# When GpSimd fetches the sorted rows of an expert pass: all at once, or four tiles ahead of TensorE

### What is the reference?

```python
def ffn(x):                                   # top-1 of 8 experts, D = 128, F = 512
    prob = softmax(x @ Wg.T)
    top1 = argmax(prob); p = prob[top1]
    y = 0
    for e in range(8):
        ye = gelu(x @ W1[e].T + b1[e]) @ W2[e].T + b2[e]
        y = y + where(top1 == e, ye * p, 0)
    return y

x = x + 0.5 * ffn(layernorm(x))
x = x + attention(layernorm(x))
x = x + 0.5 * ffn(layernorm(x))
```

### What was edited?

From the fifth tile on, GpSimd waits before it fetches tile t until TensorE has transposed tile t - 4 of the same pass. Nothing else is changed.

```diff
 RING = 4
+
+AHEAD = 4
 NS = NT + E - 1
...
                 pool.wait_ge(s_src, r + 1)
                 pool.wait_ge(s_xnd, 2 * 16 * NB * (r + 1))
                 for t in range(NT):
+                    if t >= AHEAD:
+
+                        pool.wait_ge(s_px, r * NT + t - AHEAD + 1)
                     pool.indirect_dma_start(XS[:, t, :], None, rows_d,
                                             bass.IndirectOffsetOnAxis(source[:, t:t + 1], 0))\
                         .then_inc(s_xl[t], 16)
```

### What does the profiler show before the change?

The page is one execution under the profiler, slowest core; times in us unless marked ns, Lnnn a source line. Parts: engine busy times, 40 slices in busy tenths (PEclk is TensorE's granted clock), DMA queues, the critical chain, the costliest instruction groups (busy, mean ns, idle before and its releaser), DMA issues.

```text
span 455.0 us, 8174 instructions
## 1 busy us (share of the span) xinstructions
PE 324.5 (71%) x2332; PEld 200.8 (44%) x2332; DVE 310.7 (68%) x667; ACT 297.0 (65%) x862; POOL 140.0 (31%) x222
## 2 busy tenths in 40 slices
PE   6434799918577535788878598868889863359993
PEld 6424799914133211222323223233343652359993
DVE  4740344339779979999799999989897457024431
ACT  2711455622899998999899889996676471135552
POOL 5277214420044470025010250105310107710453
PEclk9998799976679755875878778698996755669998
DMA  8574255431377999003000030002100754424540
GB/s 263 190 246 131 81 138 161 130 111 66 114 197 202 217 227 180 1 1 94 0 1 2 0 94 0 2 0 68 29 0 1 226 186 139 131 85 125 168 153 23
DMA packets 37992, 47.60 MB, mean 105 GB/s; under 512 B 4288, under 2 KB 26816, under 8 KB 37696
## 3 DMA queue, kind: packets, MB, share of 16 engines
q1 hardware_dynamic: 33616, 36.20, 29.9%
q0 software_dynamic: 2560, 6.30, 4.3%
q10 hardware_dynamic: 1776, 4.60, 2.9%
HBM read 24.02 MB, written 6.29 MB: 67 GB/s over the span
## 4 chain that ended last, share of the span: by engine, by line
PE 35%; DVE 20%; ACT 17%; issue 13%; DMA 6%; SPq 3%; another core or an unknown queue 3%; POOL 1%; DVEq 0%; POOLq 0%; ACTq 0%
PE PS L1380 10%; PE PS L1390 8%; ACT R L847 7%; DVE R L1188 6%; ACT R L855 4%; PE PS L1519 3%; DVE R L1173 3%; ACT CL L847 3%; DVE CL L1173 2%; PE PS L1322 2%; DMA R<-rows_d,R 2%; SPq L449 2%; PE PS L1501 2%; PE PS L1313 2%
## 5 line engine op out<-in xcount | busy, mean ns | idle before, releaser
L1188 DVE TENSOR_TENSOR R<-PS,MB 128x1024 int32<-128x1024 int32 (+1 forms) x96 | 98.1, 1036 | 12.3 <-PE PS L1501 12.0
L742 ACT ACTIVATE R<-PS,R 128x128 f32<-128x128 f32 x184 | 52.4, 368 | 77.0 <-PE PS L1380 32.8
L855 ACT ACTIVATE R<-R 128x1024 f32<-128x1024 f32 x64 | 80.1, 1261 | 10.6 <-DVE R L1188 10.6
L847 ACT ACTIVATE R<-R 128x384 f32<-128x384 f32 (+2 forms) x192 | 77.1, 408 | 6.9 <-DVE R L1173 6.9
L1380 PE MATMUL PS<-R 128*128 (+1 forms) x368 | 56.8, 302 | 23.4 <-issue 12.6
L1486 PE MATMUL PS<-R 64*128 64x512 bf16 (+3 forms) x256 | 40.9, 373 | 31.2 <-DVE CL L1173 15.4
L1519 PE MATMUL PS<-R,V 128*32 128x256 f32 (+3 forms) x512 | 59.5, 554 | 5.1 <-ACT R L855 5.0
L1380 PEld LDWEIGHTS PS<-R 128*128 128x128 f32 x368 | 49.7, 210 | 26.4 <-issue 24.4
L1173 DVE SCALAR_TENSOR_TENSOR R<-PS,MA 128x1024 f32<-128x1024 f32 x64 | 59.7, 949 | 0.9 <-PE PS L1486 0.7
L1390 PE MATMUL PS<-R 128*128 (+1 forms) x368 | 50.7, 282 | 0.7 <-ACT R L742 0.7
L1501 PE MATMUL PS<-QPS,R 64*128 64x512 bf16 (+3 forms) x256 | 38.8, 353 | 13.8 <-DVE R L1173 8.9
(11 more groups left out here) (162 smaller groups left out, 454.9 us busy)
## 6 DMA issues: line engine op xcount, KB each, us to landing
R<-w SPq DMA_DIRECT2D x38, 258.0 KB
R<-R SPq DMA_DIRECT2D x32, 128.0 KB, 2.4
R<-R SPq DMA_DIRECT2D x16, 256.0 KB, 8.0
QPS<-R SPq DMA_DIRECT2D x32, 128.0 KB, 2.6
R<-w ACTq DMA_DIRECT2D x8, 258.0 KB
rows_d<-X SPq DMA_DIRECT2D x8, 256.0 KB, 3.8
R<-w ACTq DMA_DIRECT2D x1, 2048.0 KB, 8.5
rows_d<-R SPq DMA_DIRECT2D x8, 256.0 KB, 2.5
```

What stands on the lines that cost most here:

```text
L742: last = act.activation(HT[:, k % 2, c * P:(c + 1) * P], PS[:, k % 2, c * P:(c + 1) * P], ACT.Gelu, bias=W1[:, k, F + c:F + c + 1])
L847: act.activation(e, e, ACT.Exp, scale=SCALE, accum_out=aggf[:, ds(s + (2 * i + par) * STEPS, 1)])\
L855: act.activation(w, w, ACT.Ln, bias=1.0, scale=1.0).then_inc(s_ln, 1)
L1188: dve.tensor_tensor(weights(v)[:, :, at:at + n].bitcast(i32), PS[:, SLOTS[slot(b_fill(v, g))], 0:n].bitcast(i32), spread(mask, 1, 2), ALU. ...
```

### How long did it take before?

| | |
|---|---|
| median of three runs | 454.05 us (451.23 to 454.23) |
| the profiled execution | 456.81 us, span 455.0 us |
| TensorE, VectorE, ScalarE, GpSimd busy | 71%, 68%, 65%, 31% of the span |
| chain that ended last | PE 35%, DVE 20%, ACT 17%, issue 13%, DMA 6%, another core or an unknown queue 3% |
| 40 to 46 us (first expert pass) | TensorE, VectorE and ScalarE busy 0.00 us, GpSimd 4.78 us; granted clock 0.65, DMA engines busy 0.35 |
| 52 to 58 us (first expert pass) | TensorE busy 6.00 us, VectorE 2.65 us, ScalarE 2.96 us, GpSimd 0.00 us; granted clock 0.99, DMA engines busy 0.38 |

### Faster or slower?

New time over old: 0.9614, so faster.

The changed kernel takes 437.12 us (median of four runs, 434.77 to 437.52) against 454.14 us before (median of four runs, 451.23 to 457.11). The ratio is 0.9614, 95% interval 0.9543 to 0.9685: faster by 17.0 us. The profiled execution took 437.52 us, span 435.7 us. The profiled execution of before lay 2.7 us above its median, so the two traces differ by 19.3 us.

What follows compares the result with a forecast made beforehand. The prediction took an early stop in both expert passes, read as GpSimd's unbroken row of fetches holding up other engines, as the bound; 22 us gained, about 1 us lost to new waits: 454 - 21 = 433 us, range 427 to 447 us.

Steps and rivals of the forecast that it cites:

- The stops vanish and give 22 us: Early in both expert passes: without the stops the first pass gains about 9.8 us, the second 12.1 us, together 22 us.
- The slow slot behind each stop: TensorE's slot pair behind each stop takes 2.07 us against 1.06 us later: up to 1 us more gained per pass.
- About 1 us goes to new waits: Loss set against the gain in the changed kernel: about 1 us for new waits.
- the scatters would start late and catch up: First pass: scatters start some 9 us late, catch up by 0.75 us each, and the last leaves nearly on time.
- after the first seven or so: Early in both passes: the unbroken row of GpSimd fetches holds up the other engines after about seven fetches.
- should land in time: Fetches from the fifth tile on: one issued four slots, some 8 us, ahead should arrive in time.

### Why was the prediction right in direction and range, and what was mis-sized?

**The cause.** The kernel before lost the time to an unbroken row of GpSimd's indirect DMAs. While sixteen of them left one behind the other, 1.25 us apart, VectorE and ScalarE were held at waits for 11.8 and 12.6 us in the first expert pass, and TensorE, which needs VectorE's copy, stood still behind them. Timelines of TensorE, VectorE and ScalarE in the kernel before:

```profile
34.51 1.14 PE L1359 MATMUL PS<-R 128*128 128x69 bf16 x16
...
46.82 0.23 DVE L1062 TENSOR_REDUCE scoef<-PS 128x23 f32<-128x69 f32 x1 [11.77 <-remote]
...
48.32 1.14 ACT L742 ACTIVATE R<-PS,R 128x128 f32<-128x128 f32 x4 [12.64 <-remote]
```

VectorE's step needs only the sums that TensorE had ready at 35.65 us, and starts at 46.82 us, 1.3 us behind the end of the last fetch (45.54 us). The change spreads the row, and TensorE's third slot starts at 38.10 instead of 48.81 us. Four facts bear it out. With the fetches spread by GpSimd fills instead, and no tie to TensorE, the third slot started at 38.85 us. With as many bytes fetched by plain DMAs of SyncE in a denser row (sixteen in 8.2 us, the rows unsorted), there was no stop at all, and the kernel took 423.94 us. With an eighth of the bytes in the same unbroken row, the stop stayed, and the kernel took 455.15 us. And rows of scatters, which move data the other way, brought stops of their own, which went when the scatters were spaced.

**"The stops vanish and give 22 us": right, a little small.** At the third slot, counted from the first fetch, the first pass is 10.8 us ahead and the second 12.0 us, 22.8 us together. The slow slot behind each stop was put at up to 1 us per pass, but the sum of 22 less 1 us takes it at nothing. It gave 1.6 and 1.8 us: TensorE no longer stands idle before that slot, and its clock in the first pass stays at 1.00 there, where it was 0.50 before. At the fifth slot both passes together are 26.1 us ahead.

**"About 1 us goes to new waits": the term that was mis-sized. It was 7.1 us.** The prediction saw that the scatters would start late and catch up, and took that to be free, though its own reading of the stop was that an unbroken row of GpSimd's DMAs holds up the others; of the second pass's scatters it said nothing. A backlog is such a row. Five scatters left from 59.37 to 65.48 us with gaps of 0.30 us, and TensorE waited 1.91 and 2.02 us; in the second pass the last fetch and three scatters cost 1.34 and 1.79 us. That is 7.06 us, and 26.1 less 7.1 is the 19.0 us by which both passes together are shorter from the first fetch to the last scatter. By the medians the gain is 17.0 us, and 437.12 us is in the range of 427 to 447 us, 4 us above the 433 us named.

**The stop comes "after the first seven or so" fetches: too simple.** In the changed kernel four fetches in a row (first pass) and five (second pass) held nobody, and with the fetches six tiles ahead instead of four, six in a row (first pass) held nobody either. But in the first pass these rows were over by 30.6 and 33.2 us, when the first slot had at most begun (32.5 us), so they say little. Eight in a row (six tiles ahead, second pass) held VectorE 4.0 us and ScalarE 3.5 us. Behind spaced fetches a row of four or five DMAs, three or more of them scatters, was enough for waits of 1.5 to 2.4 us. How long a row may be, and whether the DMAs before it count, stays open.

**A fetch issued four slots ahead "should land in time": right.** In the changed kernel no transpose behind the first waits for a fetch.

**What fell.** Traffic beside the loads of weights is not the cause: with an eighth of the bytes the stop stayed, and the DMA engines were busy 0.35 of their time in the stop of before, 0.69 in the same stretch after, and 1.01 in the fetches by SyncE. A busy GpSimd is not the cause either: with fills between the DMAs it was busier than before (5.19 of 6.00 us from 40 to 46 us), and nothing stopped there. Nor is the loading of code, as far as the trace shows it: the queues that it calls "instruction" moved nothing from 34 to 57 us in the kernel before. The scatters' stops are gone when the fetches leave six tiles ahead and the fill comes earlier, so that the scatters find no backlog; the time, 434.91 us, isn't clear of the 437.12 us, and that kernel brings a row of eight fetches with a stop of its own in the second pass.

**What isn't settled.** By what means GpSimd's DMAs hold a wait of another engine, no trace shows: the waits end with no writer on record. Whether plain DMAs issued by GpSimd do the same wasn't tried, so indirect DMAs and GpSimd's DMAs at large aren't told apart. The Trainium skill's page "DMA: Bandwidth & Descriptors", section "SWDGE vs HWDGE vs iDMA", says that for a DMA issued from GpSimd software on its cores writes the descriptors, and for one from SyncE hardware does. The traces agree as far as the names of the queues go: GpSimd's fetches ran on one called software_dynamic (478 packets from 35 to 47 us in the kernel before), SyncE's on hardware_dynamic, and the stop went when the same bytes moved from the one to the other. That the writing of descriptors holds the waits, no run here shows. The Trainium skill's page "SBUF — State Buffer", section "Who interferes with whom", says of engines that share the ports of SBUF that PE and ACT never wait on anyone. Here ScalarE was held 12.6 us by a row of GpSimd's DMAs, so by that rule a shared port isn't what held it; no run here shows what did.

### What carries over to other kernels?

Where GpSimd issues many indirect DMAs, look for stretches in which all compute engines stand idle while only GpSimd works, and compare their end with the end of its row: "busy 0.00" on three engines beside 4.78 us on GpSimd pointed to it. Issue such DMAs just ahead of their use, leave a gap between them (they left 2 us apart here without a stop), and count a backlog behind them as a new row with a stop of its own. Where a plain DMA from SyncE will do, try it: in the one run with such fetches no stop arose.

### What did the runs show of the hardware that was not expected?

An unbroken row of GpSimd's indirect DMAs held waits of VectorE and ScalarE for up to 12.6 us in the first expert pass, while the DMA engines were busy 0.35 of their time. Spaced 2.3 us apart from the fifth on, with fills between, the same fetches held none. In several stops a held wait ended 1.2 to 1.3 us behind the end of the row's last DMA: 46.82 after 45.54 us and 402.13 after 400.88 us in the kernel before, 69.52 after 68.33 us behind six scatters, 376.38 after 375.06 us behind eight fetches. Others ended within the row (393.65 us, in the row that ended at 400.88 us) or later (48.32 us, behind the one that ended at 45.54 us). A fetch took GpSimd 0.95 us for 128 rows of 128 bytes as for 128 rows of 1 KB.
